# One transformer block in one launch: value weights centred first on TensorE, two early roots on ScalarE, paced gathers and new instruction orders

## The chip, the cores and the metric

The kernel runs on all eight cores of one Trainium2 chip. Each core computes one of the eight sequences and no core waits for another. The metric is the device time of the slowest core, in microseconds. Three runs of the kernel before gave 80.18, 80.56 and 82.14 us, so the median is 80.56 us.

## What is computed

For each of 8 sequences of 1024 tokens, with vectors of 256 numbers in fp32:

```
h = table[token]                                  # gather of 1024 rows of 256
x = layernorm(h)
q, k = rotate(x Wq), rotate'(x Wk);  v = x Wv     # 8 heads of 32, xpos rotation
y = ((q k^T) * decay mask) v                      # retention over the sequence, causal
y = groupnorm over each head of y, times weight, plus bias
h = h + (silu(x Wg) * y) Wo
c = layernorm(h);  qc = int8 rounding of c by its row maximum
h = h + (qc . int8(rhs)) * row scale * column scale
```

The mean of the group norm is taken out beforehand: the columns of Wv are centred per head, so that y has no mean and only its variance has to be computed. That centring is a small product on TensorE (`centre_v`).

## The kernel before, in words

A sequence is cut into 8 tiles of 128 tokens. Each tile goes through the same stages: gather of its rows (`gather`, GpSimd), statistics (`stats1`, `aggregate1`, VectorE), reciprocal root of the variance (`rstd1`, GpSimd, by two instructions), normalisation (`normalise1`, VectorE for tiles 0 and 1, ScalarE for the others), transposition (`transpose_x`, TensorE), a split of the transposed tile into a high part (`split_high`, ScalarE) and a low part (`split_low`, VectorE), then the products with the weights: queries and keys (`project_qk`, `project_qk_rest`), values (`project_v`), gate (`gate_product`). A product in fp32 quality is made of three passes, high by high, high by low and low by high, so each weight is also split: `high_of_qk` and `split_qk`, `high_of_v` and `split_v`, `high_of_g` and `split_gate`. Later stages are rotation (`rotate`, `add_rotated`), transposition of q and k (`transpose_qk`), the state carried from tile to tile (`update`, `add_state`), scores and their mask, `recall` and `retain` into y, group norm (`square_y`, `variance`, `rstd_y`, `scale_y`, `gate_y`), `output`, and the second part: `residual`, `row_maximum`, `row_scale`, `row_inverse`, `quantise`, `transpose_q`, `copy_q`, `ffn`, `dequantise`, `add_result`, `store`.

Nothing is scheduled at run time. The table `ORDER` lists for each engine, step by step and by tile, what it issues, and each engine works through its list in that order. Steps wait on semaphores, by `after(...)` or `wait_ge(...)`. So a step that waits also holds back everything behind it on its engine.

Ahead of its list TensorE runs `WARM_UP` products of zeros (L835), each of which stands in the trace as two passes. `hold` (L729) is one more such product. SyncE requests the inputs in a fixed order: token ids, the query and key weights in two pieces, then, once the second piece has landed, the value weights. Further weights and rotation tables wait for gathers to land.

ScalarE holds one set of function tables at a time. The kernel loads the set with Silu at the start and the set with the reciprocal root once, ahead of `copy_scores 0` (L911).

## Time and profile before

| what | value |
|---|---|
| median of the runs shown | 80.56 us |
| the profiled execution: its own time | 81.21 us |
| its span on core 5, the slowest | 79.5 us |
| spans of the other cores | 78.0 to 79.3 us |
| TensorE busy (products) | 71.8 us, 90% of the span |
| VectorE, ScalarE, GpSimd busy | 49.5, 45.5, 46.3 us |
| DMA queues, mean rate | 68 GB/s over the span |

The profile shows one execution, on the slowest core. The span runs from the first to the last instruction of that core; the execution's own time is 1.7 us longer. Busy shares are means over the whole span. They say that TensorE is the engine with the most work, but not that it is never waiting, and not what it waits for in the first 17 us, where its busy time is to a large part products of zeros.

### The profile page before, as it was taken

What the parts mean: (1) busy time and instruction counts of PE and PEld (TensorE: products, weight loads), DVE (VectorE), ACT (ScalarE), POOL (GpSimd) and SP (SyncE); (2) the same over time, 40 slices, a digit from 0 to 9 for tenths busy, and PEclk for the clock granted to TensorE, in tenths of its full rate; (3) what the DMA queues carried; (4) which work ended last, traced back from release to release, by engine and by line L of the source; (5) the groups of instructions that cost most, each with busy time, mean ns of one, the idle gap of its engine ahead of it and who ended that gap; (6) DMA issues with size and microseconds to landing.
All of it is one profiled execution on the core that took longest, in us unless ns stands there. A gap on an engine that the chain in (4) does not pass through costs nothing.

```text
span 79.5 us, 2261 instructions; the slowest of 8 cores (78.0 to 79.5 us)
## 1 busy us (share of the span) xinstructions
PE 71.8 (90%) x848; PEld 58.8 (74%) x848; DVE 49.5 (62%) x145; ACT 45.5 (57%) x119; POOL 46.3 (58%) x76
## 2 busy tenths in 40 slices
PE   4999999999999999999999999989999999797300
PEld 4999997958989879999668878777776777572100
DVE  0006638493844076999555478748779979998520
ACT  6014014456835903886979763967789757698100
POOL 5375867498994033062957728589629770829700
PEclk9999999999999999999999999999999999999996
DMA  0845999265209940000000000000010100102322
GB/s 2 179 139 105 270 184 205 80 176 122 54 34 268 273 111 13 4 0 0 0 8 0 4 0 0 8 4 8 0 66 8 66 0 0 50 16 70 99 74 99
DMA packets 3403, 5.56 MB, mean 70 GB/s; under 512 B 576, under 2 KB 1984, under 8 KB 3392
## 3 DMA queue, kind: packets, MB, share of 16 engines
q1 hardware_dynamic: 3008, 4.37, 20.2%
q0 software_dynamic: 384, 1.05, 6.6%
q8 instruction: 7, 0.11, 0.7%
q14 instruction: 4, 0.03, 0.2%
HBM read 4.36 MB, written 1.05 MB: 68 GB/s over the span
## 4 chain that ended last, share of the span: by engine, by line
PE 84%; DVE 4%; POOL 3%; issue 2%; ACT 1%; DVEq 0%
PE bank_t L835 12%; PE bank_s L706 7%; PE bank_s L750 7%; PE bank_t L800 6%; PE bank_s L695 5%; PE bank_y L774 5%; PE bank_t L714 5%; PE bank_y L762 5%; PE bank_s L800 3%; PE bank_qk L677 2%; PE bank_t L724 2%; PE bank_qk L807 2%; PE bank_qk L669 2%; PE bank_s L818 2%; PE bank_qk L672 2%; PE bank_y L677 2%
## 5 line engine op out<-in xcount | busy, mean ns | idle before, releaser
L400 POOL TENSOR_TENSOR qk_rot<-rot_cos,rot_sin 128x512 f32<-128x512 f32 x8 | 10.2, 1283 | 9.5 <-DVE rot_sin L526 9.5
L835 PE MATMUL bank_t<-zeros 128*128 128x128 f32 x62 | 9.7, 334 | 1.1 <-DVE zeros L600 1.1
L835 PEld LDWEIGHTS bank_t<-zeros 128*128 128x128 f32 x62 | 9.5, 248 | 1.1 <-DVE zeros L600 1.1
L374 POOL DMA_INDIRECT h<-in_table,ids_sb x8 | 8.2, 1019 | 3.1 <-DMA ids_sb<-in_ids 1.6
L412 POOL TENSOR_SCALAR_AFFINE_SELECT sT<-sT 128x768 f32<-128x768 f32 x8 | 6.9, 863 | 4.0 <-ACT sT L898 3.9
L431 POOL TENSOR_TENSOR h<-deq,h 128x256 f32<-128x256 f32 x7 | 5.1, 725 | 3.9 <-DVE deq L592 3.7
L898 ACT COPY sT<-bank_s 128x768 f32<-128x768 f32 x8 | 6.4, 802 | 0.7 <-PE bank_s L750 0.5
L884 ACT CAST xT_hi<-bank_s 128x256 fp32r<-128x256 f32 x8 | 3.0, 374 | 6.2 <-PE bank_s L657 6.2
L553 DVE SCALAR_TENSOR_TENSOR yn<-bank_y,cols_sb,y_rstd 128x128 f32<-128x128 f32 x16 | 4.9, 345 | 2.3 <-ACT y_rstd L930 2.1
L907 ACT ACTIVATE gates<-bank_s 128x256 f32<-128x256 f32 x8 | 3.1, 383 | 5.3 <-PE bank_s L706 5.3
L407 POOL TENSOR_TENSOR y_lo<-y,y_hi 128x256 fp32r<-128x256 f32 x6 | 4.4, 733 | 2.6 <-ACT y L916 2.5
L516 DVE TENSOR_TENSOR xT_lo<-bank_s,xT_hi 128x256 fp32r<-128x256 f32 x8 | 3.4, 420 | 4.1 <-ACT xT_hi L884 3.9
L750 PE MATMUL bank_s<-qkT 32*128 32x128 f32 x128 | 5.8, 296 | 0.0
L750 PEld LDWEIGHTS bank_s<-qkT 32*128 32x128 f32 x128 | 4.3, 185 | 1.6 <-issue 0.9
L562 DVE SCALAR_TENSOR_TENSOR zT<-yn,cols_sb,gates 128x128 f32<-128x128 f32 x16 | 5.4, 381 | 0.0
L893 ACT COPY qkT<-bank_t 128x512 f32<-128x512 f32 x8 | 4.7, 582 | 1.1 <-PE bank_t L714 0.9
L800 PE MATMUL bank_t<-wo_sb,zT 128*128 128x257 f32 x20 | 5.2, 383 | 0.0
L774 PE MATMUL bank_y<-sT,v_sb 128*32 128x128 f32 x128 | 5.1, 277 | 0.0
L714 PE MATMUL bank_t<-ident,qk_rot 128*128 128x128 f32 x32 | 5.0, 277 | 0.0
L930 ACT ACTIVATE y_rstd<-bank_y 128x256 f32<-128x256 f32 x8 | 3.1, 384 | 2.9 <-PE bank_y L789 1.7
L465 DVE TENSOR_TENSOR wqk_lo<-wqk_sb,wqk_hi 128x512 fp32r<-128x512 f32 x2 | 1.4, 688 | 5.3 <-ACT wqk_hi L855 5.3
L936 ACT ACTIVATE square<-h2c 128x256 f32<-128x256 f32 x8 | 3.3, 414 | 2.2 <-DVE h2c L570 2.2
(120 smaller groups left out, 194.9 us busy)
## 6 DMA issues: line engine op xcount, KB each, us to landing
rot_sb<-in_rot_t SPq DMA_DIRECT2D x4, 384.0 KB, 4.1
out<-h SPq DMA_DIRECT2D x8, 128.0 KB, 2.0
wqk_sb<-in_w_qk SPq DMA_DIRECT2D x2, 256.0 KB, 4.5
wv_sb<-in_w_v SPq DMA_DIRECT2D x1, 320.0 KB, 3.5
wg_sb<-in_w_g SPq DMA_DIRECT2D x1, 256.0 KB, 4.4
wo_sb<-in_w_o SPq DMA_DIRECT2D x1, 256.0 KB, 6.2
rhs_sb<-in_rhs SPq DMA_DIRECT2D x1, 256.0 KB, 6.2
h<-in_table,ids_sb POOLq DMA_INDIRECT x8, 4.0
```

The lines of the kernel that those rows point to most:

```text
L374: pool.indirect_dma_start(h0[:, t, 0:D], None, table, bass.IndirectOffsetOnAxis(ap=ids_sb[:, t:t + 1], axis=0))\
L400: nc.gpsimd.tensor_tensor(qk_rot[:, t % DEEP, :], rot_cos[:, t % RING, :], rot_sin[:, t % RING, :], ALU.add).then_inc(rot_added, 1)
L412: nc.gpsimd.affine_select(out=sT[:, t % RING, 0:ACT_BANKS, :, :], in_=sT[:, t % RING, 0:ACT_BANKS, :, :], compare_op=ALU.is_ge, fill=0.0, ...
L431: nc.gpsimd.tensor_tensor(h2[:, t, :], deq[:, t % RING, :], h2[:, t, :], ALU.add)\
L562: ins = nc.vector.scalar_tensor_tensor(zT[:, t % RING, g, :], yn[:, t % RING, g * P:g * P + P], cols_sb[:, HG + g:HG + g + 1], gates[:, t ...
L706: ins = pe.matmul(ps_g, w[:, k, m * P:m * P + P], x[:, a:a + 2, k, :], start=(n + k == 0), stop=(n == 2 and k == KC - 1))
L714: ins = pe.transpose(ps_qkt[:, m, :], qk_rot[:, t % DEEP, m * P:m * P + P], ident[:, :])
L750: ins = pe.matmul(ps_s[:, h, g * P:g * P + P], qkT[rows, t % DEEP, HG + g, :], qkT[rows, t % DEEP, g, :], start=True, stop=True)
L774: ins = pe.matmul(ps_y(t)[rows, g * P:g * P + P], v_sb[:, t, g * P + h * HD:g * P + h * HD + HD], sT[:, t % RING, h, g, :], start=t + g == ...
L800: ins = pe.matmul(ps_out(t), zT[:, t % RING, k, :], wo_sb[:, k, :], start=(k == 0), stop=(k == KC - 1))
L835: pe.matmul(ps_qkt[:, 0, :], zeros[:, :], zeros[:, :], start=True, stop=True)
L898: nc.scalar.copy(sT[:, t % RING, 0:ACT_BANKS, :, :].rearrange("p h g n -> p h (g n)"), ps_s[:, 0:ACT_BANKS, :]).then_inc(s_copied, 1)
```

## The change

- SyncE requests the value weights directly after the ids, ahead of the query and key weights, and waits for nothing before it.
- TensorE runs 8 products of zeros instead of 31, then `centre_v`, then 13 products of zeros (`hold 0`), then `transpose_x 0`, then 2 products of zeros (`hold 1`). Products of zeros in `hold` go to a bank of `bank_y` instead of `bank_t`.
- The roots of tiles 0 and 1 are computed on ScalarE by one instruction each (`first_rstd`), no longer on GpSimd by two. So ScalarE begins with the table set of the reciprocal root, loads the set of Silu behind tile 1's `split_high` (`load_silu`), and loads the first set again at the old place.
- Gathers 4 to 7 also wait until rows of tiles 1 to 4 have landed.
- The lists of TensorE, VectorE, ScalarE and GpSimd are new as a whole.

The diff, with the lists cut to their first lines:

```diff
-WARM_UP = 31
+WARM_UP = 8
+HOLDS = (13, 2)
+PACE = {4: 1, 5: 2, 6: 3, 7: 4}
+RSTD_ACT = (0, 1)
...
     "tensor": """
-        transpose_x 0  hold 0  hold 0  centre_v 0  project_qk 0  transpose_x 1  project_qk_rest 0  project_v 0  project_qk 1
+        centre_v 0  hold 0  transpose_x 0  hold 1  project_qk 0  transpose_x 1  project_qk_rest 0  project_v 0  project_qk 1
...
     "vector": """
-        split_qk 0  stats1 0  aggregate1 0  stats1 1  normalise1 0  split_qk 1  aggregate1 1  split_low 0
+        split_v 0  split_qk 0  stats1 0  aggregate1 0  normalise1 0  stats1 1  aggregate1 1  split_qk 1  normalise1 1
...
     "scalar": """
-        high_of_qk 0  high_of_qk 1  split_high 0  high_of_v 0  split_high 1  high_of_g 0  copy_v 0  normalise1 2
+        high_of_v 0  high_of_qk 0  high_of_qk 1  first_rstd 0  split_high 0  first_rstd 1  split_high 1  load_silu 0
...
     "gpsimd": """
-        gather 0  gather 1  gather 2  rstd1 0  gather 3  rstd1 1  gather 4  gather 5  double_mean 0  rstd1 2
-        double_mean 1  split_gate 0  gather 6  rstd1 3  gather 7  double_mean 2  add_rotated 0  add_rotated 1
+        gather 0  gather 1  gather 2  gather 3  double_mean 0  double_mean 1  gather 4  gather 5  rstd1 2
+        split_gate 0  gather 6  rstd1 3  gather 7  add_rotated 0  add_rotated 1  rstd1 4  add_rotated 2
...
             sp.dma_start(ids_sb[:, :], ids).then_inc(loaded_ids, 16)
+            sp.dma_start(wv_sb[:, :], w_v).then_inc(loaded_v, 16)
             for c in range(KC):
                 sp.dma_start(wqk_sb[:, c, :], w_qk[:, c, :]).then_inc(loaded_qk[c], 16)
-            sp.wait_ge(loaded_qk[1], 16)
-            sp.dma_start(wv_sb[:, :], w_v).then_inc(loaded_v, 16)
...
                 after(loaded_ids, 16)
+                if t in PACE:
+                    pool.wait_ge(gathered[PACE[t]], 16)
...
-            def hold(_):
-                pe.matmul(ps_qkt[:, 0, :], zeros[:, :], zeros[:, :], start=True, stop=True)
+            def hold(k):
+                for _ in range(HOLDS[k]):
+                    pe.matmul(bank_y[:, 1, 0:P], zeros[:, :], zeros[:, :], start=True, stop=True)
...
+            def first_rstd(k):
+                a, b = GROUPS1[k]
+                act.wait_ge(mv1_done, b)
+                nc.scalar.activation(rstd1_sb[:, a:b], mv1[:, a:b, 1], ACT.Abs_reciprocal_sqrt, bias=EPS, scale=1.0)\
+                  .then_inc(rstd1_act, 1)
+
+            def load_silu(_):
+                nc.scalar.preload_act_table_set("silu_and_others")
```

What the new lists change is seen best in the instructions themselves. On TensorE the start of the program was, up to the values of tile 1 (`wv_sb` are the value weights, `zeros` the products of zeros, `xhat` the normalised tile):

```order
L835 MATMUL bank_t<-zeros 128x128 x31
L657 MATMUL bank_s<-ident,xhat 128x128 x2
L729 MATMUL bank_t<-zeros 128x128 x2
L685 MATMUL bank_t<-wv_sb 128x128 x4
L669 MATMUL bank_qk<-wqk_hi,xT_hi 128x512 x2
L672 MATMUL bank_qk<-wqk_lo,xT_hi 128x512 x2
L657 MATMUL bank_s<-ident,xhat 128x128 x2
```

and with the change TensorE begins so:

```order
L844 MATMUL bank_t<-zeros 128x128 x8
L693 MATMUL bank_t<-wv_sb 128x128 x4
L738 MATMUL bank_y<-zeros 128x128 x13
L665 MATMUL bank_s<-ident,xhat 128x128 x2
L738 MATMUL bank_y<-zeros 128x128 x2
L677 MATMUL bank_qk<-wqk_hi,xT_hi 128x512 x2
L680 MATMUL bank_qk<-wqk_lo,xT_hi 128x512 x2
L665 MATMUL bank_s<-ident,xhat 128x128 x2
```

The four products of `centre_v` now stand between the products of zeros and ahead of the first transposition, so every later step of TensorE stands behind the landing of the value weights.

On VectorE the first steps were (`mv` is mean and variance of a tile, `wqk_lo` and `wv_lo` are low parts of weights, `xT_lo` the low part of a transposed tile):

```order
L465 TENSOR_TENSOR wqk_lo<-wqk_sb,wqk_hi 128x512
L494 BN_STATS stats_sb<-h 128x6
L498 BN_AGGR mv<-stats_sb 128x2
L494 BN_STATS stats_sb<-h 128x6
L511 TENSOR_SCALAR xhat<-h,mv,rstd_sb 128x256
L465 TENSOR_TENSOR wqk_lo<-wqk_sb,wqk_hi 128x512
L498 BN_AGGR mv<-stats_sb 128x2
L516 TENSOR_TENSOR xT_lo<-bank_s,xT_hi 128x256
L511 TENSOR_SCALAR xhat<-h,mv,rstd_sb 128x256
```

and with the change:

```order
L475 TENSOR_TENSOR wv_lo<-bank_t,wv_hi 128x512
L470 TENSOR_TENSOR wqk_lo<-wqk_sb,wqk_hi 128x512
L499 BN_STATS stats_sb<-h 128x6
L503 BN_AGGR mv<-stats_sb 128x2
L519 TENSOR_SCALAR xhat<-h,mv,rstd_sb 128x256
L499 BN_STATS stats_sb<-h 128x6
L503 BN_AGGR mv<-stats_sb 128x2
L470 TENSOR_TENSOR wqk_lo<-wqk_sb,wqk_hi 128x512
L519 TENSOR_SCALAR xhat<-h,mv,rstd_sb 128x256
L524 TENSOR_TENSOR xT_lo<-bank_s,xT_hi 128x256 x2
```

The low part of the value weights has moved to the very front: the first statistics now stand behind it, and with it behind `centre_v`. The normalisation of tile 0 no longer stands behind the statistics of tile 1.

At the end of the program VectorE went from the last `residual` (into `h2c`) to the end so:

```order
L570 SCALAR_TENSOR_TENSOR h2c<-h,mv,bank_s 128x257
L575 TENSOR_REDUCE amax<-h2c 128x1
L592 SCALAR_TENSOR_TENSOR deq<-bank_s,x_scale,rhs_scale 128x256
L580 TENSOR_SCALAR c_scale<-amax 128x1
L585 RECIPROCAL c_inv<-c_scale 128x1
```

and with the change:

```order
L578 SCALAR_TENSOR_TENSOR h2c<-h,mv,bank_s 128x257
L593 RECIPROCAL c_inv<-c_scale 128x1
L600 SCALAR_TENSOR_TENSOR deq<-bank_s,x_scale,rhs_scale 128x256
L583 TENSOR_REDUCE amax<-h2c 128x1
L588 TENSOR_SCALAR c_scale<-amax 128x1
L593 RECIPROCAL c_inv<-c_scale 128x1
```

One `dequantise` no longer stands between the last row maximum and its scale, but one stands ahead of that maximum.

## Rows read from the trace of the kernel before

**Rows 1.** Timeline, core 5, start: start, length, engine, line, operation, count, [idle before].

```profile
5.63 1.27 ACT L855 CAST wqk_hi<-wqk_sb 128x512 fp32r<-128x512 f32 x2 [3.56 <-DMA wqk_sb<-in_w_qk]
...
6.97 0.42 DVE L494 BATCH_NORM_STATS2 stats_sb<-h 128x6 f32<-128x256 f32 x1
...
9.07 0.40 DVE L511 TENSOR_SCALAR xhat<-h,mv,rstd_sb 128x256 f32<-128x256 f32 x1
...
10.64 0.38 PE L657 MATMUL bank_s<-ident,xhat 128*128 128x128 f32 x2
...
11.30 1.06 PE L685 MATMUL bank_t<-wv_sb 128*128 128x128 f32 x8
...
11.46 0.43 DVE L516 TENSOR_TENSOR xT_lo<-bank_s,xT_hi 128x256 fp32r<-128x256 f32 x1 [1.30 <-ACT xT_hi L884]
...
12.40 0.59 ACT L859 CAST wv_hi<-bank_t 128x512 fp32r<-128x512 f32 x1 [0.97 <-PE bank_t L685]
...
13.02 0.69 DVE L470 TENSOR_TENSOR wv_lo<-bank_t,wv_hi 128x512 fp32r<-128x512 f32 x1
...
14.74 0.18 DVE L498 BATCH_NORM_AGGREGATE mv<-stats_sb 128x2 f32<-128x6 f32 x1
...
16.14 1.27 POOL L380 TENSOR_TENSOR wg_lo<-wg_sb,wg_hi 128x512 fp32r<-128x512 f32 x1
17.46 0.50 PE L706 MATMUL bank_s<-xT_hi,wg_hi 128*128 128x256 f32 x2
```

**Rows 2.** Timeline of cores 0 and 1 at three places, same columns.

```profile
6.54 1.28 ACT L855 CAST wqk_hi<-wqk_sb 128x512 fp32r<-128x512 f32 x2 [4.47 <-DMA wqk_sb<-in_w_qk]
...
9.24 0.43 DVE L494 BATCH_NORM_STATS2 stats_sb<-h 128x6 f32<-128x256 f32 x1 [1.64 <-DMA h<-in_table,ids_sb]
...
18.36 0.51 PE L706 MATMUL bank_s<-xT_hi,wg_hi 128*128 128x256 f32 x2
```

**Rows 3.** Chain that ended last, core 5: start, length, engine, bank, line, count.

```profile
28.47 0.66 PE bank_y L677 x2
...
32.14 0.46 PE bank_y L677 x2
...
41.19 0.57 PE bank_y L774 x16
...
42.68 0.44 PE bank_y L774 x16
```

**Rows 4.** Timeline, core 5, from the last output product to the end.

```profile
70.03 1.12 PE L800 MATMUL bank_s<-wo_sb,zT 128*128 128x257 f32 x4
...
71.71 0.42 DVE L575 TENSOR_REDUCE amax<-h2c 128x1 f32<-128x256 f32 x1
...
72.05 0.47 DVE L592 SCALAR_TENSOR_TENSOR deq<-bank_s,x_scale,rhs_scale 128x256 f32<-128x256 f32 x1
...
72.44 0.14 DVE L580 TENSOR_SCALAR c_scale<-amax 128x1 f32<-128x1 f32 x1
...
75.47 0.49 DVE L597 SCALAR_TENSOR_TENSOR h<-h2c,deq 128x256 f32<-128x256 f32 x1
```

**Rows 5.** Warm-up products (L835) by window, cores 5, 4, 2: busy (count), granted clock, DMA.

```profile
9.20:10.20 1.00, 1.00 (x12) 1.00 (x11) 1.00 0.86 255
...
5.20:6.20 1.00, 1.00 (x12) 1.00 (x11) 1.00 0.95 344
...
6.20:7.20 1.00, 1.00 (x6) 1.00 (x6) 1.00 0.57 86
```

**Rows 6.** Groups of instructions by form, core 5: line, engine, operation, count | busy us, mean ns.

```profile
L941 ACT ACTIVATE rstd_sb<-sum 128x1 f32<-128x1 f32 x8 | 1.5, 198 | 0.1
```

**Rows 7.** Timeline, core 5, ScalarE at the reload of its tables.

```profile
37.73 1.28 ACT L911 ACT_TABLE_LOAD   x1
...
39.02 0.80 ACT L898 COPY sT<-bank_s 128x768 f32<-128x768 f32 x1
```

**Rows 8.** Busy time by window, core 5: PE, PEld, DVE, ACT, POOL, clock, DMA share, GB/s.

```profile
2.00:4.00 2.00, 2.00 (x11) 2.00 (x11) 0.00 (x0) 0.07 (x1) 0.66 (x1) 1.00 0.87 177
```

More of the change, by code:

```diff
@@ L55 @@
-        project_qk_rest 5  project_v 5  gate_product 6  return_rhs 0  project_v 6  gate_product 7  transpose_qk 2
-        project_v 7  project_qk 6  scores 0  project_qk_rest 6  transpose_qk 3  scores 1  recall 1  retain 0
-        scores 2  update 2  retain 1  transpose_qk 4  variance 0  project_qk 7  variance 1  transpose_qk 5  scores 3
-        project_qk_rest 7  output 0  recall 2  recall 3  scores 4  update 3  retain 2  turn 3  retain 3  update 4
-        scores 5  update 5  variance 2  transpose_q 0  output 1  variance 3  recall 4  update 6  retain 4
@@ new lines @@
+        project_qk_rest 1  project_v 1  transpose_x 2  gate_product 0  project_qk 2  transpose_x 3  project_v 2
+        gate_product 1  project_qk_rest 2  project_v 3  transpose_x 4  gate_product 2  transpose_qk 0  project_qk 3
+        gate_product 3  transpose_x 5  project_v 4  update 0  project_qk_rest 3  transpose_x 6  gate_product 4
+        project_qk 4  gate_product 5  project_v 5  transpose_qk 1  project_qk_rest 4  transpose_x 7  project_v 6
+        project_qk 5  return_rhs 0  gate_product 6  project_v 7  gate_product 7  project_qk_rest 5  update 1
@@ new lines @@
+        scores 0  transpose_qk 2  project_qk 6  scores 1  recall 1  transpose_qk 3  scores 2  retain 0  update 2
+        retain 1  project_qk_rest 6  transpose_qk 4  variance 0  scores 3  transpose_qk 5  project_qk 7
+        project_qk_rest 7  output 0  variance 1  recall 2  update 3  retain 2  turn 3  scores 4  recall 3  update 4
+        retain 3  update 5  scores 5  variance 2  output 1  transpose_q 0  variance 3  recall 4  update 6  retain 4
+        transpose_qk 6  recall 5  retain 5  ffn 0  output 2  variance 4  transpose_q 1  scores 6  transpose_qk 7
@@ new lines @@
+        recall 6  ffn 1  variance 5  output 3  retain 6  scores 7  output 4  variance 6  recall 7  retain 7  output 5
+        variance 7  transpose_q 2  output 6  transpose_q 3  ffn 2  output 7  transpose_q 4  ffn 3  transpose_q 5
+        ffn 4  transpose_q 6  ffn 5  transpose_q 7  ffn 6  ffn 7""",
+    "vector": """
+        split_v 0  split_qk 0  stats1 0  aggregate1 0  normalise1 0  stats1 1  aggregate1 1  split_qk 1  normalise1 1
+        split_low 0  split_low 1  stats1 2  stats1 3  aggregate1 2  aggregate1 3  shift1 2  stats1 4  aggregate1 4
+        stats1 5  split_low 2  aggregate1 5  rotate 0  shift1 3  split_low 3  rotate 1  stats1 6  aggregate1 6
+        stats1 7  aggregate1 7  shift1 4  split_low 4  split_low 5  add_state 0  split_low 6  rotate 2  rotate 3
+        quantise_rhs 0  split_low 7  rotate 4  add_state 1  rotate 5  copy_masked 0  centre_o 0  copy_masked 1
+        add_state 2  copy_masked 2  rotate 6  scale_y 0  copy_masked 3  gate_y 0  residual 0  add_state 3
+        row_maximum 0  scale_y 1  row_scale 0  row_inverse 0  gate_y 1  copy_masked 4  add_state 4  add_state 5
+        rotate 7  scale_y 2  residual 1  row_maximum 1  copy_masked 5  add_state 6  scale_y 3  gate_y 2  gate_y 3
+        row_scale 1  row_inverse 1  dequantise 0  residual 2  scale_y 4  copy_masked 6  gate_y 4  row_maximum 2
+        dequantise 1  row_scale 2  residual 3  scale_y 5  row_inverse 2  copy_masked 7  gate_y 5  row_maximum 3
+        row_scale 3  residual 4  row_inverse 3  scale_y 6  row_maximum 4  row_scale 4  gate_y 6  residual 5
+        row_inverse 4  row_maximum 5  scale_y 7  row_scale 5  gate_y 7  row_inverse 5  residual 6  dequantise 2
+        row_maximum 6  row_scale 6  residual 7  row_inverse 6  dequantise 3  row_maximum 7  row_scale 7
+        row_inverse 7  dequantise 4  dequantise 5  dequantise 6  dequantise 7  add_result 7""",
@@ L501, in shift1 @@
                 a, b = GROUPS1[k]
-                after(rstd1_done, k + 1)
+                after(rstd1_done, k + 1 - count_below(RSTD_ACT, k))
                 after(mv1_done, b)
@@ L509, in normalise1 @@
                 after(xt_done, t - RING + 1)
-                after(rstd1_done, group_of(GROUPS1, t) + 1)
+                if group_of(GROUPS1, t) in RSTD_ACT:
+                    after(rstd1_act, count_below(RSTD_ACT, group_of(GROUPS1, t) + 1))
+                else:
+                    after(rstd1_done, group_of(GROUPS1, t) + 1 - count_below(RSTD_ACT, group_of(GROUPS1, t)))
                 nc.vector.tensor_scalar(xhat[:, t % RING, :], h0[:, t, 0:D], mv1[:, t, 0:1], rstd1_sb[:, t:t + 1],
```

64 lines of the change are left out of this document (22 added, 42 removed).

## The prediction

> **What bounds the kernel now.** I read the chain that ended last first, then the timeline of its ends, then the same places on the other cores. The chain is TensorE's almost throughout. Up to 10.8 us it is products of zeros; the first real work, the transposition of tile 0, starts at 10.64 although its input, the normalised tile, was ready at 9.07 + 0.40 = 9.47 [rows 1]. From 17.46 us on, where the first gate product starts, it is real work back to back, up to the last output product, which ends some 1.1 us after 70.03 [rows 1, 4]. So three stages have different limits.
>
> Stage one ends with the first gate product. It waited for the low part of the gate weights, which GpSimd finished at 16.14 + 1.27 = 17.41; GpSimd had waited for the mean and variance of tile 3, out at 14.74 + 0.18 = 14.92 [rows 1]. So that start follows VectorE's statistics by 17.46 - 14.92 = 2.54 us. Core 1 reaches the same point only at 18.36 [rows 2] and ends with core 5: core 5 lost what it led by at the very end, after its last computation. Stage two, 17.46 to about 71.1, is TensorE's own work of 53.7 us. Stage three, 71.1 to the last VectorE instruction at 75.47 + 0.49 = 75.96 [rows 4], is a chain through one tile, and then the store and the end of the span at 79.5.
>
> **Stage one, step by step, with core 5's durations.** Everything on TensorE and VectorE now hangs on the landing of the value weights (320 KB). The nearest row is the first piece of the query and key weights (256 KB), which held the same place in the queue: it had landed at 5.63 on core 5 and at 6.54 on core 0 [rows 1, 2]. In proportion 64 KB more cost up to 0.4 us at 177 GB/s [rows 8]; I take 5.8 on core 5, and keep 5.2 and 7.0 as ends. Then
>
> - `centre_v`, eight passes, 1.06 at full speed [rows 1], the double at half speed. Eight passes take some 0.9 when others follow. Part is slow, so it ends at about 7.1.
> - its high part 0.59, low part 0.69, then the low part of the first query piece, also 0.69 [rows 1], each with a handover of up to 0.1: 9.2. ScalarE's casts of the query weights (1.27 for two [rows 1]) run beside the last two.
> - statistics 0.42, mean and variance 0.18 [rows 1]: 9.85. First root on ScalarE: 0.198 by the root of one column further down [rows 6], so 10.15 with its two handovers. Normalisation 0.40 [rows 1]: 10.6.
>
> So the transposition starts at 10.65, as before (10.64). The products of zeros fit under this: 26 passes by 0.112 us (11 or 12 touch a microsecond at full speed [rows 5]) are 2.9 us from 7.1, done at 10.0. The 23 products dropped save nothing by themselves; they only made room, and `centre_v`, 0.9 us on TensorE, leaves the stretch behind the transposition. But that gain is idle time again before the gate product, since VectorE sets it: behind 10.6 stand statistics and variance of tile 1 (0.60), 0.69, 0.41 and a first low part 0.43, which ends at about 12.8; the low part of tile 1 waits for its transposition and cast and ends at 13.65; two more statistics and variances are 1.2. Variance 3 is out at 14.85 instead of 14.92. On GpSimd one 0.2 us instruction (`double_mean 1`) no longer stands ahead of the gate weights. The gate product starts at 17.2 instead of 17.46: **-0.25 us**. Ends: -1.0, if the weights land at 5.2 and TensorE is fast at once; for the other, see the first rival.
>
> The second table load on ScalarE is new: 1.28 us [rows 7], from 13.2 to 14.5, then the high part of the gate weights 0.63, done at 15.1; GpSimd comes to them at 16.0. Its cover is thus 0.9 us. The copy of tile 0's values follows at 15.5, which holds back `project_v 1` by 0.1 us, in time that TensorE spends waiting anyway. Cost nothing. In the trace the instruction behind the load at 37.73 starts at 39.02, directly on its end, and the load began as soon as the instruction before was done. The Trainium skill (ScalarE: Activation LUTs, What ACT_TABLE_LOAD costs) adds a drain of about 1380 ns to such a load, 2.66 us for each switch. By that figure the gate weights would come half a microsecond late and stage one would gain nothing but lose 0.2; the trace disagrees, so the sum goes by the row.
>
> The waits of gathers 4 to 7 are met when they are reached: gather 4 now stands behind the variance of tile 1, whose rows it waits for, and 5 to 7 wait for tiles whose rows landed before VectorE used them; gather 4 is issued at about 11.4. Cost nothing; what hides it is VectorE's place for these tiles. If a gather were late, the rotation tables and the output weights, which SyncE requests behind gathers 4 and 7, would be too.
>
> **Stage two.** The same products. In the chain the same step appears at two lengths: the rest of the query product takes 0.46 or 0.66, `retain` 0.44 or 0.57 [rows 3]; the long form has a wait in it. They occur four and five times, so 4 x 0.20 + 5 x 0.13 = 1.45 us in these two kinds. A new order moves such waits about, and I can't tell from rows which fall away. I take 0 and keep -1.2 and +0.8.
>
> **Stage three.** The last output product is now issued ahead of one `transpose_q` and one `ffn` which stood before it, 0.44 us of TensorE, and two adjacent `transpose_q` that waited on each other are parted. VectorE reaches the gating of tile 7 without `residual 6` and `dequantise 2` ahead. So the product starts about 0.6 earlier. After it, one `dequantise` (0.47) and an inverse (0.15) stand ahead of the last row maximum, while that between maximum and scale has gone; it cost 72.44 - 72.13 = 0.3 [rows 4]. Net -0.6 + 0.6 - 0.3 = -0.3; as the first `dequantise` partly fills what was a wait I take **-0.4 us**, ends -0.8 and +0.3.
>
> Sum against the profiled execution: 81.21 - 0.25 - 0.4 = 80.55. That execution lies 0.65 above the median of the runs, so against the median: 80.56 - 0.65 = **79.9 us**.
>
> **The rivals.** *TensorE stays at 1.2 GHz (slower).* In every window of the warm-up the granted clock is 1.00, but the passes come at half the rate at first: 6 or 7 touch a microsecond, 11 or 12 later. Core 4 is at the full 2.4 GHz from 5.2, core 2 is not yet at 6.2 to 7.2 [rows 5], all after uninterrupted products since 1.11. Now 16 passes of 0.22 us end at 4.7, and TensorE stands until 5.8 or later. On those two cores the rise came 4 to 6.2 us behind the first product. Counted anew from 5.8, that is 9.9 to 12.0: `centre_v` takes 1.8, the chain above is 0.5 later, and the products of zeros end at 11.6 to 12.7 (34 passes from 5.8, 0.22 us each before the rise, 0.112 behind it) and hold back the transposition. Weights landing at 6.6, as on core 0, add up to 0.8. I take 12.5 for the slowest core; the gate product, 6.6 behind it as above, starts at 19.1: +0.75 against core 1, +1.6 against core 5. With the end's -0.4 this gives 80.56 + 1.2 - 0.4 = 81.4 us; if TensorE stays slow through all 34 passes (7.6 us), 82.7. From a rise at 8 us on the products of zeros delay the transposition; the whole gets slower than before from one at about 10.5 on any one core. For it: one slow core of eight is enough. Against: stage one has little slack, but some cores led by 1 us. Chance 0.20.
>
> *The new order removes waits in stage two (faster).* If two thirds of the 1.45 us go, 79.9 - 1.0 = 78.9. For: the waits are there. Against: VectorE is as full as before towards the end. 0.17. *It adds waits*: 79.9 + 0.8 = 80.7, and more if it meets a late start. 0.10.
>
> *The gathers are held back: the weights don't land early for nothing.* If 320 KB stand ahead of gather 0, it lands 320 / 177 = 1.8 us later: 8.8 on core 5, where VectorE wants it at 9.2, but 11.0 on core 1, where it landed at 9.24 [rows 2, 8]. Core 1's tile 0 is then normalised at 12.4, the gate product starts at 19.0, +0.65 there, and the time is 80.56 + 0.65 - 0.4 = 80.8. The Trainium skill (DMA: Bandwidth & Descriptors, Queues, rings and completion order) says that each DMA engine takes turns between the queues that have work; the gathers have a queue of their own, so by that rule they would not wait for all 320 KB. No row shows which holds. 0.06.
>
> **How the numbers follow.** Forecast 0.47, rivals 0.20, 0.17, 0.10 and 0.06. Two per cent, about what a measurement of this kernel can tell from no change, is 1.6 us: faster is below 78.95, slower above 82.17. Faster: most of the second rival's spread and the edge of the forecast, 0.15. Slower: a quarter of the first rival and the edges of the others, 0.07. Same 0.78. The range leaves out 0.1 on each side: 78.5 to 81.5.
>
> **What would show it.** Right: the value weights landed before 6.6 on all cores, transposition 0 at 10 to 11, first gate product at 16.9 to 18.1, the table load 1.28 us and hidden, 58 us from there to the last VectorE instruction. Wrong: passes at half rate after 8 us, a first statistics that waits for a gather, a gate product that waits for ScalarE's cast, or a stage from gate product to last output product that differs from 53.7 by over 1 us.

## Result and profile after the change

The changed kernel takes 82.83 us (median of four runs, 82.39 to 83.54); the kernel before took 80.47 us in the runs beside it. The ratio is 1.031, with a 95% interval from 1.022 to 1.041: slower by 2.4 us, where 79.9 was forecast. Some executions are in a slower state; the ratios, and the times given for the experiments below, leave them out. The profiled execution took 82.92 us. The page of its slowest core, core 7:

```profile
span 81.0 us, 2219 instructions; the slowest of 8 cores (78.2 to 81.0 us)
PE 71.2 (88%) x828; PEld 57.4 (71%) x828; DVE 51.5 (64%) x145; ACT 46.5 (57%) x122; POOL 45.8 (56%) x72
```

VectorE's busy time has grown from 49.5 to 51.5 us, though it computes the same. TensorE is as busy as before but the span is 1.5 longer: it waits more. The other cores have spans of 78.2 to 79.3, as before the change. Milestones over the eight cores, read from their timelines:

| us | before: median core, slowest | changed: median core, slowest |
|---|---|---|
| transposition 0 starts | 10.7, 11.5 | 10.3, 11.8 |
| first gate product starts | 17.8, 18.4 | 17.6, 19.1 |
| from there to the last VectorE instruction | 58.1, 58.3 | 58.6, 59.2 |
| last VectorE instruction starts | 75.8, 76.6 | 76.2, 78.3 |

So there are two losses: the median core takes 0.5 us longer behind the gate product, and at the last VectorE instruction the slowest core is 2.1 us behind the median where it was 0.8. And of the 0.4 us by which the median transposition is earlier, 0.2 are left at the gate product. The causes show on core 7. First its start on TensorE, with VectorE's first normalised tile (timeline: start, length, engine, line, operation, count, [idle before]), then GpSimd, VectorE, ScalarE and TensorE around the first gate product:

```profile
1.11 3.78 PE L844 MATMUL bank_t<-zeros 128*128 128x128 f32 x16 [1.11 <-DVE zeros L608]
6.37 2.05 PE L693 MATMUL bank_t<-wv_sb 128*128 128x128 f32 x8 [1.48 <-DMA wv_sb<-in_w_v]
8.21 3.64 PE L738 MATMUL bank_y<-zeros 128*128 128x128 f32 x26
...
11.34 0.41 DVE L519 TENSOR_SCALAR xhat<-h,mv,rstd_sb 128x256 f32<-128x256 f32 x1 [0.34 <-ACT rstd_sb L922]
11.81 0.44 PE L665 MATMUL bank_s<-ident,xhat 128*128 128x128 f32 x2
...
14.56 1.28 ACT L926 ACT_TABLE_LOAD   x1
...
15.85 0.62 ACT L872 CAST wg_hi<-wg_sb 128x512 fp32r<-128x512 f32 x1
...
16.94 1.27 POOL L385 TENSOR_TENSOR wg_lo<-wg_sb,wg_hi 128x512 fp32r<-128x512 f32 x1
16.99 1.24 DVE L509 SCALAR_TENSOR_TENSOR shift_sb<-mv,rstd_sb 128x2 f32<-128x2 f32 x1 [1.12 <-POOL rstd_sb L393]
...
18.27 1.09 ACT L888 ACTIVATE xhat<-h,shift_sb,rstd_sb 128x256 f32<-128x256 f32 x2 [1.53 <-DVE shift_sb L509]
...
18.92 0.44 PE L665 MATMUL bank_s<-ident,xhat 128*128 128x128 f32 x2 [1.15 <-ACT xhat L888]
```

TensorE stands 1.48 us until the value weights land. Then `centre_v` takes 2.05 us for eight passes, twice the 1.06 of [rows 1]: it is at the lower of its two levels, 1.2 GHz, as the 16 passes before it were (3.78 us). The granted clock in the profile is 1.00 all the same. Two things then end almost together: `hold 0` at about 11.8, and VectorE's chain behind `centre_v`, whose normalised tile is out at 11.34 + 0.41 = 11.75. The same steps on core 6, whose weights had landed when TensorE came to them, and on core 0, whose weights landed only 0.24 us earlier than those of core 7, but where `centre_v` ran at full speed:

```profile
4.59 1.13 PE L693 MATMUL bank_t<-wv_sb 128*128 128x128 f32 x8
5.56 3.07 PE L738 MATMUL bank_y<-zeros 128*128 128x128 f32 x26
9.62 0.44 PE L665 MATMUL bank_s<-ident,xhat 128*128 128x128 f32 x2 [0.99 <-DVE xhat L519]
...
6.13 1.13 PE L693 MATMUL bank_t<-wv_sb 128*128 128x128 f32 x8 [1.24 <-DMA wv_sb<-in_w_v]
...
10.65 0.44 PE L665 MATMUL bank_s<-ident,xhat 128*128 128x128 f32 x2 [0.48 <-DVE xhat L519]
```

Of the 1.16 us between the transpositions of cores 0 and 7, the landing makes 0.24 and the slow `centre_v` 0.92.

The second thing to see is `shift1`, a step of VectorE ahead of the normalisations on ScalarE, two columns wide. It starts 0.05 us behind a 128x512 instruction of GpSimd, lasts 1.24 us and ends with it (18.23 and 18.21). It is so on all eight cores. Before the change it took 0.16 us. The same happens once more, to a large VectorE instruction (core 7):

```profile
41.88 1.26 POOL L405 TENSOR_TENSOR qk_rot<-rot_cos,rot_sin 128x512 f32<-128x512 f32 x1
...
41.97 1.73 DVE L483 TENSOR_TENSOR wo_sb<-wo_sb 128x512 f32<-128x512 f32 x1
...
43.10 1.32 POOL L417 TENSOR_SCALAR_AFFINE_SELECT sT<-sT 128x768 f32<-128x768 f32 x1
43.62 0.41 DVE L541 TENSOR_TENSOR sT<-bank_s,upper 128x256 f32<-128x256 f32 x1
44.18 0.73 PE L759 MATMUL bank_s<-qkT 32*128 32x128 f32 x16 [1.02 <-DVE sT L541]
```

The last instruction of `centre_o` took 0.69 us before. Now VectorE waits for GpSimd, then GpSimd's mask (1.32 us, 0.87 when alone) for VectorE, and TensorE waits 1.0 us for the copy of masked scores behind it. The Trainium skill (SBUF — State Buffer, "two separate sides") says that VectorE and GpSimd share a pair of SBUF ports as an exclusive lock for a whole instruction, which a VectorE operation with two SBUF inputs needs against a GpSimd operation that reads SBUF: whichever starts first has it, and the other is blocked. These rows agree; both held VectorE instructions have two inputs in SBUF, and the GpSimd instructions beside them read SBUF.

### The profile page after: what moved, and what is told of

Read it like the earlier page. It is cut to its first block, busy times and chain, and to the rows that moved or that the text cites. A ratio compares the mean times of both kernels' runs of the same rounds, so it can differ in the third digit from the quotient of the medians.

```text
span 81.0 us, 2219 instructions; the slowest of 8 cores (78.2 to 81.0 us)
## 1 busy us (share of the span) xinstructions
PE 71.2 (88%) x828; PEld 57.4 (71%) x828; DVE 51.5 (64%) x145; ACT 46.5 (57%) x122; POOL 45.8 (56%) x72
## 4 chain that ended last, share of the span: by engine, by line
PE 57%; DVE 14%; DMA 11%; POOL 6%; issue 6%; ACT 2%; SPq 0%; POOLq 0%
DMA wv_sb<-in_w_v 6%; PE bank_t L809 6%; PE bank_y L783 5%; PE bank_s L759 5%; PE bank_y L738 5%; DMA h<-in_table,ids_sb 4%; PE bank_y L771 4%; PE bank_s L714 4%; PE bank_s L703 4%; PE bank_t L722 3%; POOL rstd_sb L393 3%; PE bank_t L693 3%; PE bank_s L665 2%; PE bank_qk L685 2%; PE bank_t L732 2%
## 5 line engine op out<-in xcount | busy, mean ns | idle before, releaser
L417 POOL TENSOR_SCALAR_AFFINE_SELECT sT<-sT 128x768 f32<-128x768 f32 x8 | 7.4, 920 | 4.5 <-ACT sT L907 4.4
L475 DVE TENSOR_TENSOR wv_lo<-bank_t,wv_hi 128x512 fp32r<-128x512 f32 x1 | 0.7, 691 | 8.1 <-ACT wv_hi L868 8.1
L934 ACT ACTIVATE y<-bank_y 128x256 f32<-128x256 f32 x8 | 3.1, 384 | 3.2 <-PE bank_y L783 3.2
L888 ACT ACTIVATE xhat<-h,shift_sb,rstd_sb 128x256 f32<-128x256 f32 x6 | 3.5, 598 | 2.2 <-DVE shift_sb L509 2.2
L844 PE MATMUL bank_t<-zeros 128*128 128x128 f32 x16 | 3.8, 431 | 1.1 <-DVE zeros L608 1.1
```

The lines of the kernel that those rows point to most:

```text
L417: nc.gpsimd.affine_select(out=sT[:, t % RING, 0:ACT_BANKS, :, :], in_=sT[:, t % RING, 0:ACT_BANKS, :, :], compare_op=ALU.is_ge, fill=0.0, ...
```

## Experiments

Three theories. **The collisions**: the moved `double_mean 1` and `centre_o` put two VectorE instructions behind a GpSimd instruction that holds them. **The hanging start**: TensorE and VectorE now begin with the value weights, and the latest core counts. **The lists**: the new order of later steps is worse.

**One part undone at a time.** e1_mean and e2_centre_o take one collision away each, e3_warm11 fills some of TensorE's wait, e4_tail has the end of all lists in the old order.

```diff
 e1_mean, gpsimd:    ... gather 5  rstd1 2
+double_mean 1
 split_gate 0 ...    (and it goes from its place ahead of gather 4)
 e2_centre_o, vector: ... quantise_rhs 0  split_low 7  rotate 4
+centre_o 0
 add_state 1  rotate 5  copy_masked 0 ...    (and it goes from behind copy_masked 0)
 e3_warm11:
-WARM_UP = 8
+WARM_UP = 11
```

> The changed kernel with one step moved: double_mean 1 stands again between rstd1 2 and split_gate 0 on GpSimd. Theory A (the two engines exclude each other: shift1 2 on VectorE starts 0.05 us behind the 1.27 us split of the gate weights and is held to its end): shift1 2 takes 0.16 us instead of 1.24 on every core, the first gate product starts 0.7 us earlier on every core relative to the first transposition (6.6 us behind it instead of 7.3), and the time falls by 0.5 to 0.7 us, to about 82.2. Rival (the long shift1 is only how the wait shows and nothing hangs on it): the first gate product stays 7.3 behind the transposition, the time stays at 82.8.

Measured: 82.45 us (82.17 to 83.14), ratio to before 1.025 (1.019 to 1.031). `shift1` is back at 0.16 us on every core, and from transposition 0 to the gate product it is 6.6 on five cores instead of 7.3 on all. The time fell by 0.4, less than the 0.5 to 0.7 expected: two cores stayed at 7.3, and the slowest core was 2.1 above the median core instead of 1.8.

> The changed kernel with centre_o 0 moved on VectorE from behind copy_masked 0 to ahead of add_state 1, where VectorE waits 2.4 us. Theory A: the last instruction of centre_o took 1.73 us instead of 0.69 since GpSimd's add_rotated ran beside it, and TensorE waited 1.0 us for copy_masked 1; without that wait the stretch from first gate product to last output product falls from 52.7 us by 0.6 to 1.0 and the time by as much, to about 82.0. Rival (another engine is just as late there): TensorE's wait of 1.0 us goes over to ScalarE or GpSimd, and the stretch stays within 0.2 us of 52.7.

Measured: 82.07 us (81.51 to 82.17), ratio 1.019 (1.016 to 1.022). From the gate product to the last VectorE instruction it is 57.5 us on seven cores instead of 58.6: 1.1 us gained, and 0.6 less than the kernel before needs. The time fell by 0.8.

> The changed kernel with 11 products of zeros ahead of centre_v instead of 8. Theory B (the slowest core is the one whose TensorE stands idle and slow while the value weights come late): TensorE works until 5.9 us instead of 4.8, so that centre_v is slow (over 1.3 us) on fewer cores and the latest first transposition comes by 11.4 instead of 11.8; cores whose weights land before 5.9 start up to 1 us later. Time lower by 0.3 to 0.6 if the clock made the slowest core, the same or up to 0.5 higher if the late landing did.

Measured: 82.32 us, ratio 1.026 (1.018 to 1.033). The slowest core is now 0.9 above the median core (means over the runs) instead of 1.8, its span 0.8 shorter; but 2.3 us instead of 1.8 lie outside it. Only products ahead of `centre_v` were added here, so most of the slowest core's lateness came from standing idle and being slow then, and not from the landing itself.

> The changed kernel whose lists keep the new order up to retain 7, copy_masked 7, copy_scores 7 and mask_scores 7 and have what is left in the order of the kernel before. Theory C (the new order of the end costs 0.4 us between the last output product and the last VectorE instruction): that stretch goes from 5.85 back to 5.44 us, the last output product starts within 0.3 us of where it did, and the time falls by 0.2 to 0.4. Rival (as predicted, the new order starts the last output product 0.6 earlier): that product starts 0.6 us later relative to the first gate product and the time stays or rises by up to 0.3.

Measured: 84.36 us, ratio 1.046 (1.043 to 1.050): worse by 1.5. The stretch behind the last output product is the old one again (5.43 us instead of 5.85), but the stretch ahead of it grew by 1.6 (core 1). So the new end isn't what costs the time: behind the new middle, which this run keeps, the old end is worse. Whether the new lists as a whole are better is left to f4_late.

**Both collisions away, the start back, the mirror, and the later lists alone.** f1_both is e1_mean and e2_centre_o together. f2_start has the old start too; f3_mirror and f4_late start from the kernel before.

```diff
 f2_start, tensor:
-centre_v 0  hold 0  transpose_x 0  hold 1
+transpose_x 0  hold 0  centre_v 0      (WARM_UP = 31, HOLDS = (2,))
 f3_mirror, gpsimd of the kernel before:
-rstd1 2  double_mean 1  split_gate 0
+rstd1 2  split_gate 0  double_mean 1
```

> The changed kernel with both moves together: double_mean 1 back between the roots of tiles 2 and 3 and split_gate on GpSimd, and centre_o 0 ahead of add_state 1 on VectorE. Theory of the shared lock (a small VectorE instruction that starts behind a 128x512 GpSimd instruction is held to its end): the two moves pay separately, 0.5 from the first and 1.05 from the second, measured from transposition 0 to the last VectorE instruction: 65.9 in the changed kernel, so 64.3 to 64.5 here. Theory of the early landing (what is left of the loss is in the start, which now hangs on the landing of the value weights and on TensorE's clock): the slowest core stays 1.5 to 2.5 above the median core, and the time is 80.9 to 81.7, still above the kernel before. Rival, that stage one only shifts waits: the first move is swallowed by the next wait, and the stretch stays at 64.8.

Measured: 81.14 us (80.21 to 81.38), ratio 1.004 (0.999 to 1.009). From transposition 0 to the last VectorE instruction 64.0 to 64.2 on five cores instead of 65.9: the two add up to 1.8. In its trace `shift1` just beats GpSimd (core 0):

```profile
15.06 0.16 DVE L509 SCALAR_TENSOR_TENSOR shift_sb<-mv,rstd_sb 128x2 f32<-128x2 f32 x1 [1.13 <-POOL rstd_sb L393]
...
15.17 1.27 POOL L385 TENSOR_TENSOR wg_lo<-wg_sb,wg_hi 128x512 fp32r<-128x512 f32 x1
```

Cores 1, 3 and 5, with a late start, lose 0.8 to 1.0 more at a second place: gather 7 lands late for them, and with it transposition 7 (core 3). Core 7 of the changed kernel lost 0.6 there.

```profile
25.18 0.43 DVE L499 BATCH_NORM_STATS2 stats_sb<-h 128x6 f32<-128x256 f32 x1 [1.67 <-DMA h<-in_table,ids_sb]
...
27.48 0.44 PE L665 MATMUL bank_s<-ident,xhat 128*128 128x128 f32 x2 [0.97 <-DVE xT_lo L524]
```

> As f1_both, but the start is again that of the kernel before: 31 products of zeros, transposition 0, 2 products of zeros, then centre_v; split_v and high_of_v at their old places; the value weights requested behind the query and key weights. The two roots on ScalarE, the paced gathers and all later lists stay those of the changed kernel. Theory of the early landing: the spread over the cores falls back to 0.5 to 1.0 above the median core, the first gate product is at 17.0 to 18.0, and with 57.5 from there to the last VectorE instruction the time is 79.3 to 79.9, below the kernel before. Rival, that the spread comes from the gathers or the later lists: the slowest core stays over 1.5 above the median core and the time is 81 or more.

Measured: 82.16 us, ratio 1.017 (1.011 to 1.022). The spread did fall to 0.8, but the time missed by 2.3, by an error of the edit: `high_of_v` stood ahead of the root of tile 1 on ScalarE, so that root waited for `centre_v`; the gate product followed transposition 0 by over 8 us.

> The kernel before with one edit: double_mean 1 behind split_gate on GpSimd, instead of ahead of it. Theory of the lock: the shift of group 2 (0.16 us in the kernel before) lasts 1.2 us on every core, normalisation 2, transposition 2 and the first gate product come later by 0.5 to 1.1, and the time is 81.0 to 81.5. What the prediction held (a 0.18 us step taken from in front of split_gate makes it start earlier): 80.2 to 80.4. Rival, that the gate product waits for something else as late: 80.5, no change, with a long shift.

Measured: 81.53 us (80.98 to 82.12), ratio 1.008 (1.004 to 1.013). One step of 0.18 us moved from in front of `split_gate` to behind it costs 0.8 us in the kernel before (0.7 by the ratio). The pair on core 1:

```profile
16.33 1.27 POOL L380 TENSOR_TENSOR wg_lo<-wg_sb,wg_hi 128x512 fp32r<-128x512 f32 x1
...
16.38 1.24 DVE L504 SCALAR_TENSOR_TENSOR shift_sb<-mv,rstd_sb 128x2 f32<-128x2 f32 x1 [1.11 <-POOL rstd_sb L388]
```

> The kernel before up to the first gate product on every engine (its start, its requests, both roots on GpSimd, gathers not held back), and from there on the lists of the changed kernel, with centre_o 0 ahead of add_state 1. Theory that the changed lists are good behind the first gate product once that one collision is gone: 57.4 to 57.6 from the first gate product to the last VectorE instruction instead of 58.0 to 58.3 in the kernel before, so 79.8 to 80.0. Rival, that the later lists gain only behind the other start: 80.5. If the roots on ScalarE and the paced gathers matter, f2_start and this one differ by more than 0.5.

Measured: 80.68 us, ratio 0.999 (0.996 to 1.003), some 0.7 above what was expected. The stretch is as short as expected, 57.4 to 57.8 us, and the last VectorE instruction starts at 75.8 at the latest instead of 76.6. But the span runs 2.8 to 4.4 us beyond that start, by 2.6 to 4.0 in the kernel before: SyncE's last stores stand still on several cores. It is seen in the kernel before too, on core 5, the slowest (SyncE's issues, two in 1.96 us; on core 0 each takes 0.33):

```profile
75.31 1.96 SPq L361 DMA_DIRECT2D out<-h  x2
```

**The start mended, requests, pace.** g1_start is f2_start with `high_of_v` behind the root of tile 1, early request and 25 products of zeros. g2_late_req and g3_req add SyncE's early request to f4_late and to the kernel before. g4_nopace is f1_both with `PACE = {}`.

```diff
 g2_late_req, g3_req:
+            sp.dma_start(wv_sb[:, :], w_v).then_inc(loaded_v, 16)
             for c in range(KC):
                 sp.dma_start(wqk_sb[:, c, :], w_qk[:, c, :]).then_inc(loaded_qk[c], 16)
-            sp.wait_ge(loaded_qk[1], 16)
-            sp.dma_start(wv_sb[:, :], w_v).then_inc(loaded_v, 16)
```

> As f2_start (both moves against the lock; transposition 0, 2 products of zeros and then centre_v on TensorE), with three differences: high_of_v stands behind the root of tile 1 on ScalarE, no longer ahead of it (in f2_start the root waited for centre_v there, and TensorE 0.7 for the normalisation); the value weights are requested ahead of the query and key weights as in the changed kernel; 25 products of zeros instead of 31. Theory of the early landing (TensorE's start must not hang on the value weights): transposition 0 at 9.0 to 10.3 on every core, no pass at half speed behind 8 us, first gate product at 16.4 to 17.2 on every core, the slowest core 0.3 to 0.9 above the median core, time 78.8 to 79.8, faster than the kernel before. Rival, that the spread over the cores comes from somewhere else (gathers, clock): slowest core over 1.3 above the median core, time 80.6 to 81.4.

Measured: 80.81 us, ratio 1.003 (0.999 to 1.007), a microsecond above what was expected. Transposition 0 starts at 9.5 to 10.5, the slowest core's span is 0.3 shorter than that of the kernel before, 78.5 against 78.8 in the mean; but 2.3 us lie outside it instead of 1.7. Core 7 had its gate product at 18.05: ScalarE cast the value weights at 12.97, though TensorE's passes for them had ended before 11.5.

> f4_late (the kernel before up to the first gate product, changed lists behind it, centre_o moved) with one more part of the change: the value weights requested directly behind the ids and the wait of SyncE taken away. In f4_late four cores had centre_v 0.3 to 0.9 late for these weights, and SyncE's last stores stood still for 0.6 to 2.1 us on six of eight cores, so that the span ran 3.0 to 4.4 us past the start of the last VectorE instruction; in the kernels with the early request that stretch is 2.7 to 3.1. If the early request is what ends both: centre_v 0.9 behind transposition 0 on all cores, 2.7 to 3.1 at the end, and 79.2 to 79.9. Rival, that the standing stores come from the timing of the end, not from SyncE's list: 3.0 to 4.4 stays, time 80.2 to 80.7.

Measured: 80.83 us, ratio 1.004 (1.001 to 1.007). `centre_v` is on time everywhere, but the end still takes up to 3.8 us: the early request is not what lets the stores run.

> The kernel before with only SyncE's part of the change: the value weights requested directly behind the ids, no wait. The prediction's reading (the early request is harmless and gives back the late centre_v of some cores): 80.0 to 80.4, centre_v 0.9 or less behind transposition 0 on all cores. With the stores no longer standing still at the end 79.8 to 80.2. Rival, that the value weights now hold up the query and key weights, and these hold up split_qk and the statistics: split_qk 0 later by 0.5 to 1 and 80.8 to 81.3.

Measured: 80.94 us, ratio 1.006 (1.004 to 1.009): slower by half a microsecond, though the trace shows `centre_v` 0.7 behind transposition 0 on all cores, and no later milestones than before. The early request does not pay; where it costs isn't settled.

> f1_both without the waits of gathers 4 to 7. The prediction held that these waits cost nothing (gathers held back: 0.06 of chance, at most 0.9 us). If so: 80.9 to 81.4, the same as f1_both. Rival, that unpaced gathers crowd the DMA queues in the start and delay the weights or tiles 2 and 3: 81.6 to 82.5. Rival, that the waits do hold GpSimd back on some cores: 80.3 to 80.8.

Measured: 81.30 us, ratio 1.008 (1.004 to 1.012), against 1.004 for f1_both: within the intervals, so the waits of the gathers cost nothing that these runs can tell.

**The start by itself, from both sides, and the number of products.** h1_warm22 and h2_warm31 are g1_start with 22 and 31 products of zeros. h3_start_only is the changed kernel with the start of h2_warm31 and both collisions left in. h4_hang is the kernel before with the hanging start on all four engines (value weights requested, centred and split first); the rest of its order stays.

> g1_start with 22 products of zeros ahead of transposition 0 instead of 25, nothing else changed. Theory that the time outside the span hangs on the length of TensorE's instruction list (23 products of zeros in all: 1.7 to 1.9 outside; 26 and 27: 2.2 to 2.9; 33: 1.7): here 24 in all, so 1.7 to 1.9 outside the slowest span, spans as in g1_start or up to 0.3 shorter on cores with a late clock, time 79.8 to 80.3, faster than the kernel before. Rival, that the 2.3 belongs to g1_start's other edits (the place of high_of_v, the early request): 2.2 or more outside, time 80.6 to 80.9.

Measured: 80.53 us, ratio 0.999 (0.995 to 1.003), 1.8 us outside the span, and 0.2 above what was expected. In the profiled run (82.61 us) cores 6 and 7 had their first query product 2.7 us later than the others: ScalarE stood still for 4.6 us although transposition 0 had been done since 10.1 (core 7).

```profile
13.64 0.37 ACT L893 CAST xT_hi<-bank_s 128x256 fp32r<-128x256 f32 x1 [4.59 <-remote]
```

> g1_start with 31 products of zeros, nothing else changed. By the same theory 1.7 outside the span (as f2_start, 33 in all); transposition 0 later by up to 0.9 where the clock rose early, so 10.0 to 11.0, first gate product 16.9 to 18.0, the slowest core at 78.4 to 79.0: time 80.1 to 80.7. Rival: 2.2 or more outside, time over 80.9.

Measured: 81.40 us, ratio 1.009 (1.006 to 1.013), 1.7 us outside. The time missed: the first query product starts at 12.5 to 13.4 on four cores instead of 11.5 to 12.4.

> The changed kernel with only the start on TensorE mended: 31 products of zeros, transposition 0, 2 products of zeros, centre_v; split_v behind split_low 0, high_of_v behind the root of tile 1. double_mean 1 and centre_o stay where the change put them, so both collisions with GpSimd stay. If the losses add up, this is h2_warm31 plus 1.5 to 1.7 from the collisions: 81.7 to 82.4, with the slowest core under 1.0 above the median core instead of 1.8. If the start alone were the cause of the loss: 80.4 to 80.8. If the start had no part in it: 82.7 to 83.0.

Measured: 82.45 us, ratio 1.021 (1.017 to 1.025). The slowest core is only 0.5 above the median core, and the median core is 1.0 slower than in the changed kernel. The slowest core decides, so the old start still gains 0.4 us. The sum missed: this is 0.9 above h2_warm31 in the mean and not 1.5 to 1.7, so behind this start the two collisions cost only half of what they cost behind the hanging one.

> The kernel before with the changed start alone: value weights requested first, 8 products of zeros, centre_v, 13 products of zeros, transposition 0, 2 products of zeros; split_v and high_of_v first on VectorE and ScalarE. Roots, gathers and all later lists stay those of the kernel before. Theory of the early landing: the median core does not move by more than 0.3, the slowest core lies 1.3 to 2.0 above it instead of 0.6, time 81.2 to 82.0. What the prediction held (the start is covered by the landing of the first tile): 80.0 to 80.5. Rival, that TensorE's earlier start pays on the good cores and the bad ones catch up: 79.5 to 80.0.

Measured: 81.25 us, ratio 1.004 (1.000 to 1.008); mean span of the slowest core 79.4 against 78.9, of the median core 78.5 against 78.2. The loss is 0.5 us in the mean and 0.3 by the ratio, at the edge of what the runs can tell. Its rows on core 0 are those of core 7 after the change:

```profile
6.19 2.05 PE L685 MATMUL bank_t<-wv_sb 128*128 128x128 f32 x8 [1.30 <-DMA wv_sb<-in_w_v]
8.03 4.35 PE L729 MATMUL bank_y<-zeros 128*128 128x128 f32 x26
```

**The wait filled.** i1_fill12 and i2_fill14 are f1_both with products of zeros moved from behind `centre_v` to ahead of it, 23 in all as before.

```diff
 i1_fill12:
-WARM_UP = 8
-HOLDS = (13, 2)
+WARM_UP = 12
+HOLDS = (9, 2)      (i2_fill14: 14 and (7, 2))
```

> f1_both with 12 products of zeros ahead of centre_v and 9 behind it, instead of 8 and 13: the same 23 in all, in other places. Theory that the wait of TensorE for the value weights is what makes cores late (it stands 0.9 to 1.5 us, and is then at half rate up to 8 us or later): the wait is 0 to 0.8 here, no core has its transposition 0 later than 10.9, the slowest core is 0.5 to 1.0 above the median core instead of 1.7, time 79.9 to 80.3, below the kernel before. Rival, that the late landing alone sets it, with or without the wait: spread 1.5 and time 80.8 to 81.2. Outside the span 1.7 to 1.9 if that hangs on the number of products in all, 2.2 or more if it hangs on the first number.

Measured: 80.20 us (79.77 to 80.58, twelve runs) against 80.59, ratio 0.995 (0.992 to 0.998). **It beats both kernels**, the one before by half a per cent (0.4 us) and the changed one by some 2.6 us. The slowest core is 0.5 above the median core. The core whose weights landed last still waits, but goes on at full speed, where core 7 of the changed kernel took 2.05:

```profile
6.87 1.13 PE L693 MATMUL bank_t<-wv_sb 128*128 128x128 f32 x8 [1.29 <-DMA wv_sb<-in_w_v]
7.83 2.17 PE L738 MATMUL bank_y<-zeros 128*128 128x128 f32 x18
11.39 0.44 PE L665 MATMUL bank_s<-ident,xhat 128*128 128x128 f32 x2 [1.39 <-DVE xhat L519]
```

Transposition 0 is at 10.6 to 11.4, later than I had said; the theory holds by the spread and the time. But the run changes two things: it also has four products of zeros fewer behind `centre_v`, and on late cores with 13 there, these held the transposition (e1_mean, core 0: tile ready at 10.99, transposition at 11.88). e3_warm11, which left them as they were, took the spread from 1.8 to 0.9; the split between the two isn't measured.

> The same with 14 ahead of centre_v and 7 behind it. Same theory: no wait for the value weights on any core, spread 0.5 to 0.9, transposition 0 at 9.5 to 10.5, but on cores whose weights land at 4.7 centre_v now comes 0.7 later, so the median core loses 0 to 0.3: time 79.8 to 80.4. Rival as in i1_fill12: 80.8 to 81.2.

Measured: 80.66 us, ratio 1.004 (1.000 to 1.007), above the 80.4 that was expected. The spread is 0.3, but the median core is 0.8 slower than in i1_fill12. Core 0 shows a cause: with only 7 products behind `centre_v` TensorE runs dry for 1.8 us before transposition 0, and the query products behind it come at the lower level (granted clock 0.56 from 11.46 to 13.30 us):

```profile
10.56 0.44 PE L665 MATMUL bank_s<-ident,xhat 128*128 128x128 f32 x2 [1.83 <-DVE xhat L519]
...
11.46 1.06 PE L677 MATMUL bank_qk<-wqk_hi,xT_hi 128*128 128x512 f32 x2
12.31 1.05 PE L680 MATMUL bank_qk<-wqk_lo,xT_hi 128*128 128x512 f32 x2
```

On core 7 of the changed kernel, without such a gap, the first of them takes 0.73. Cores 1, 2 and 4 of i2_fill14 are like core 0. Cores 3, 5, 6 and 7 have the same gap of 1.83 us, but a granted clock of 1.00 and 0.73 us.

## Why the prediction was wrong

The account, by the means of the runs: the two collisions 1.9 us (82.9 to 81.0, f1_both); the hanging start put into the kernel before 0.5 (h4_hang). Together 2.4, about what was measured; by the ratios it is 2.2 and 0.3. That they add up so well is partly luck, since the parts depend on each other. Undone singly, the collisions gave back 0.4 and 0.9 (e1_mean, e2_centre_o), together 1.9, and behind the old start only 0.9 (h3_start_only against h2_warm31). So both causes are shown, and their sizes are those of this kernel as a whole. The new lists come to nothing in the time (f4_late), although they shorten the stretch behind the gate product by 0.5 to 0.6; the waits of the gathers cost nothing that shows (g4_nopace), and the roots on ScalarE weren't tried alone.

- **Stage one, -0.25.** The step "no longer stands ahead of the gate weights" is the one that failed, with its sign. I counted 0.2 us of GpSimd as gained; it was this instruction that let `shift1` start before `split_gate`. Put behind `split_gate` in the kernel before, it costs 0.8 us (f3_mirror). The gate product came 7.3 us behind transposition 0 on every core, not 6.55; without the collision 6.6 (f1_both, core 0: 9.88 to 16.49). The trace of before had the evidence, `split_gate` at 16.14 [rows 1] only 0.11 behind `shift1`, but I did not read this row (core 5), since it is so short:

```profile
16.03 0.16 DVE L504 SCALAR_TENSOR_TENSOR shift_sb<-mv,rstd_sb 128x2 f32<-128x2 f32 x1 [1.11 <-POOL rstd_sb L388]
```

- **The landing** of the value weights (taken 5.8, ends 5.2 and 7.0) was right on four cores, where `centre_v` waited until 6.0 to 6.4. On the others it began at 4.6 to 4.8 without a wait, earlier than the ends allowed. Transposition 0 (10.65) came at 9.6 to 10.7 on seven cores and at 11.8 on core 7.
- **The slowest core.** The first rival (0.20) names what happened on core 7: it waits for the weights and is then at the lower level. Its gate product at 19.1, measured 19.11, is luck: it had the transposition at 12.5 and 6.6 from there, and the trace has 11.81 and 7.3, of which 0.7 is the collision. It also laid the delay on the products of zeros; on core 7 VectorE's chain ended just as late, while on core 0 of e1_mean the products did hold the transposition, by 0.9 us. Its 81.4 lies near the 81.14 of f1_both, where mainly this loss is left, but h4_hang has it at 0.3 to 0.5 us and not at the rival's 1.2. Its chance was too low: a core was 1.6 us or more above the median core in each of the four runs, and "one slow core of eight is enough" was the argument for it.
- **Stage two, 0** with ends -1.2 and +0.8. The figure was right by luck: 52.7 on seven cores, 52.6 on the median core before, as a sum of two: new lists some -1.0 (51.6 us on core 0 of f1_both), the collision at `centre_o` +1.1. That collision is the same failure as in stage one, and it costs more of the time. Late cores add 0.6 to 1.0 at gather 7, which no step foresaw. The 1.45 us of waits were also misread from [rows 3]: the two query products that have 0.66 and 0.46 in the chain last equally long in the timeline (core 5).

```profile
28.40 0.73 PE L677 MATMUL bank_y<-wqk_hi,xT_lo 128*128 128x512 f32 x2
...
31.90 0.71 PE L677 MATMUL bank_y<-wqk_hi,xT_lo 128*128 128x512 f32 x2
```

- **Stage three, -0.4**: measured +0.4 (5.44 to 5.85). The two terms behind the output product, +0.6 and -0.3, were about right. The third, the product starting 0.6 earlier, shortens stage two and not this one, and is part of the -1.0 there. The cut was badly chosen: output product 7 now stands ahead of one more `ffn`, so the stretch behind it grows while the whole shrinks. Behind the new middle, the new end is worth 1.2 us from the gate product to the last VectorE instruction (58.6 instead of 59.7 on core 1, e4_tail).
- **The table load** cost 1.28 us and was hidden: the cast of the gate weights starts at 15.85, 0.01 behind its end, and is done at 16.47, before GpSimd comes to them at 16.94. Of the roots on ScalarE f2_start shows only that they must not stand behind a step that waits for TensorE.

The sum missed a kind of cost: each step was priced by its own duration and by what waits for it, none by what starts beside it on the other of these two engines.

## What to carry to other kernels

When a list is reordered, look for VectorE instructions with two SBUF inputs that start just behind a long GpSimd instruction. In this case both such instructions, of 2 and of 512 columns, were held until that one ended, so a tiny step ahead of the long one can be worth several times its own length (0.18 us against 0.8 here); put what others wait for in front. Where all cores run the same start, price it by the core whose transfer lands last, and keep TensorE busy up to that landing; divide the filling between both sides of the step that needs the transfer: 12 and 9 products were better here than 8 and 13 or 14 and 7 (i1_fill12, f1_both, i2_fill14).

## What the runs showed of the hardware

- A VectorE instruction of 128x2 took 0.16 us ahead of a GpSimd instruction of 1.27 us and 1.24 us when it came 0.05 behind it; a 128x512 took 0.69 or 1.73.
- After 1.2 to 1.5 us of standing still ahead of the value weights TensorE's passes came at either level (`centre_v` 1.13 us on core 0, 2.05 on core 7 of the changed kernel), while the granted clock of these stretches was 1.00 on both. After 1.83 us without work the next products came at the lower one on four cores of i2_fill14 (granted clock 0.55 to 0.62) and at the higher one on the other four (1.00).
- The time outside the slowest span was 1.7 to 2.1 us in the compared runs of every kernel but two: 2.2 to 2.5 in e3_warm11 and 1.9 to 2.7 in g1_start, with 26 and 27 products of zeros in all. With 23, 24 and 33 it was not seen. What it is stays open.
- ScalarE standing for 2 to 5 us with nothing to wait for (g1_start, h1_warm22) and SyncE's last stores standing for up to 2 us (the kernel before, f4_late) stay open too. In the traces of f4_late and g2_late_req, from the start of the last VectorE instruction to the end of the span the median core takes 3.5 us instead of 2.9; that is as much as their lists gain.
